# Cross-attention and rank-summed FFN on eight cores: transposes by DMA, half tiles in PSUM, and work moved to GpSimd

### Which function is being tuned?

```python
def _fp8_quant_dequant(t):
    scale = 448.0 / jnp.maximum(jnp.max(jnp.abs(t)), 1e-12)
    q = jnp.clip(t * scale, -448.0, 448.0).astype(jnp.float8_e4m3fn)
    return q.astype(jnp.float32) / scale

def reference(x, ctx, mask, factors, bias):        # x, ctx: (4, 1024, 1024) f32
    n = _layernorm(x)
    x = x + (einsum('bmk,bkn->bmn', _fp8_quant_dequant(n), _fp8_quant_dequant(ctx)) + mask)
    n = _layernorm(x)                              # factors: (8, 1024, 1024) f32
    return x + einsum('btd,rde->bte', n, factors) / math.sqrt(8) + bias
```

### What was edited?

- The normalised tile n is no longer transposed on TensorE. ScalarE writes it twice from `xo`: as f32 to `ps_t` (`norm`) and as f16 to SBUF (`high`); VectorE writes the f16 rest (`low`); one transposing DMA for each tile (`flip`, 512 KB, from SyncE) moves both halves, transposed, to `nT`. The source has three buffers.
- Token tile 2 is not taken along with tiles 0 and 1 any more; products 2 to 7 run whole, behind the chunks and ahead of the first FFN group.
- The quantising of the ctx tiles and of x tile 4 goes in halves of 512 columns, with the offset in `ps_t`. ScalarE scales ctx tile 0 (`lift` on VectorE before).
- GpSimd adds the two column halves of every odd x tile (`fold`), so that ScalarE's row sum of it reads 512 columns. GpSimd quantises x tile 7 too (VectorE before) and sums factor units 4 to 7 (VectorE before: 4, 5 and 6 alone, and unit 7 by GpSimd); VectorE sums unit 13.
- ScalarE issues the loads of factor units 12 to 15, inside its list.
- The x stream comes earlier than the ctx stream; the lists of all engines are reordered.

```diff
-STREAM = list('xxx' + 'cxx' * 3 + 'xcxx' + 'cxx' * 2 + 'c' * 10)
+STREAM = list('xxxx' + 'xxxc' * 4 + 'c' * 12)
...
-Q_POOL = [('x', t) for t in (0, 1, 2, 3, 5, 6)]
+Q_POOL = [('x', t) for t in (0, 1, 2, 3, 5, 6, 7)]
+Q_HALVES = [('x', 4)] + [('c', k) for k in range(KT)]
...
 SCALAR_ORDER
...
+    offset.x6 above.x5 floor.x5 above.x6 scale.x7 offsettop.c0 scaletop.c0 scaleend.c0 offsetend.c0 scale.c1
+    offsettop.c1 offsetend.c1 scale.c2 offsettop.c2 floor.x6 offsetend.c2 scale.c3 offsettop.c3 offsetend.c3
...
+    scale.c7 load.12 offsettop.c7 offsetend.c7 offset.x7 bound.00 above.x7 load.13 floor.x7 square.0 square.1
+    high.0 norm.0 high.1 square.2 norm.1 square.3 high.2 norm.2 bound.01 high.3 square.4 norm.3 fhigh.00
+    fhigh.01 high.4 norm.4 square.5 square.6 high.5 load.14 norm.5 square.7 high.6 norm.6 load.15 high.7 norm.7
...
 POOL_ORDER
...
+    floor.x0 round.x0 round.x1 less.x0 less.x1 round.x2 less.x2 round.x3 less.x3 round.x5 less.x5 mask.7
+    round.x6 less.x6 fours.4 twos.4 fours.5 ones.4 fours.6 twos.5 ones.5 twos.6 fours.7 ones.6 twos.7 ones.7
+    round.x7 fours.8 fours.9 twos.8 less.x7 fours.10 fours.11 way.1 twos.9 twos.10 bias.0 bias.1 twos.11 bias.2
...
 TENSOR_ORDER
...
-    sumb.1 third.0 chunk.0 chunk.1 third.1 third.2 suma.2 sumb.2 chunk.2 third.3 chunk.3 third.4 chunk.4 third.5
-    chunk.5 chunk.6 third.6 chunk.7 third.7 suma.3 product.3 turn.0 sumb.3 turn.1 product.4 turn.2 product.5
-    fmax.0 product.6 turn.3 second.00 second.01 turn.4 product.7 turn.5 second.02 second.03 turn.6 second.04
-    turn.7 second.05 fmax.1 second.07 second.06 second.15 second.13 second.11 second.10 second.16 second.14
+    sumb.1 chunktop.0 chunktop.1 chunkend.0 suma.2 chunktop.2 sumb.2 chunktop.3 chunkend.1 chunkend.2 chunkend.3
+    chunktop.4 suma.3 chunkend.4 chunktop.5 chunkend.5 sumb.3 chunkend.6 chunktop.6 chunktop.7 chunkend.7
+    product.2 product.3 product.4 product.5 fmax.0 product.6 product.7 second.00 second.01 second.02 second.03
+    second.04 second.05 fmax.1 second.07 second.06 second.15 second.13 second.11 second.10 second.16 second.14
     second.17 second.12
...
+SYNC_ORDER = """
+    load.0 load.1 load.2 load.3 load.4 load.5 load.6 load.7 load.8 load.9 load.10 flip.0 load.11 flip.1 flip.2
+    flip.3 flip.4 flip.5 store.0 flip.6 flip.7 store.1 store.2 store.3 store.4 store.5 store.6 store.7 store.8
+    store.9 store.10 store.11 store.12 store.13 store.14 store.15
+"""
...
+            def flip(t):
+                sp.wait_ge(lo_done, t + 1)
+                sp.dma_start_transpose(nT[:, t, :, :].rearrange("p s (k n) -> p (s k) n", k=KT),
+                                       halves(t).rearrange("p s n -> p (s n)")).then_inc(n_turned[t], 16)
...
+            def fold(c):
...
+                po.tensor_tensor(fold_slot(c), src[:, 0:H], src[:, H:D], ALU.add).then_inc(folded, 1)
...
             def norm(t):
                 act.wait_ge(scale_done, t + 1)
-                act.activation(nbuf[:, t % 2, :], xo[:, t, :], ACT.Identity, bias=ln_col(t, L_NMR),
+                if t >= 1:
+                    act.wait_ge(lo_done, t)
...
+                if t >= TOP_AFTER[0]:
+                    act.wait_ge(fmax_read, 1)
+                act.activation(ps_t[:, :], xo[:, t, :], ACT.Identity, bias=ln_col(t, L_NMR),
                                scale=ln_col(t, L_R)).then_inc(n_done, 1)
...
             def high_n(t):
-                act.wait_ge(nt_done, t + 1)
-                act.activation(nT[:, t, 0, :], ps_t[:, :], ACT.Copy).then_inc(hi_done, 1)
...
+                if t >= NB:
+                    act.wait_ge(n_turned[t - NB], 16)
+                act.activation(halves(t)[:, 0, :], xo[:, t, :], ACT.Identity, bias=ln_col(t, L_NMR),
+                               scale=ln_col(t, L_R)).then_inc(hi_done, 1)
...
             def low_n(t):
+                dve.wait_ge(n_done, t + 1)
                 dve.wait_ge(hi_done, t + 1)
-                dve.tensor_tensor(nT[:, t, 1, :], ps_t[:, :], nT[:, t, 0, :], ALU.subtract).then_inc(lo_done, 1)
+                dve.tensor_tensor(halves(t)[:, 1, :], ps_t[:, :], halves(t)[:, 0, :], ALU.subtract) \
+                    .then_inc(lo_done, 1)
...
             def ffn(cb, t):
                 g = FFN_SEQ.index((cb, t))
-                pe.wait_ge(lo_done, t + 1)
+                pe.wait_ge(n_turned[t], 16)
```

More of the change, by code:

```diff
@@ L8 @@
 from contextlib import ExitStack
+from functools import partial
 import numpy as np
@@ L72 @@
 SCALAR_ORDER = """
[L73 to L82, removed]
@@ L83 @@
-    fhigh.10 fhigh.11
+    sum.0 sum.1 dev.0 dev.1 sum.2 sum.3 dev.2 sum.4 dev.3 sum.5 sum.6 dev.4 sum.7 dev.5 dev.6 dev.7 sum.8 sd.0
+    sum.9 dev.8 dev.9 sum.10 sum.11 sum.12 dev.10 dev.11 dev.12 sum.13 sum.14 sum.15 dev.13 sum.16 dev.14 dev.15
+    sum.17 dev.16 dev.17 sum.18 sum.19 dev.18 dev.19 sum.20 sum.21 sum.22 dev.20 sum.23 dev.21 dev.22 dev.23
+    sum.24 dev.24 sum.25 dev.25 sum.26 sum.27 dev.26 dev.27 sum.28 sum.29 sum.30 dev.28 sum.31 dev.29 dev.30
+    dev.31 sroot.0 scale.x0 scale.x4 offsettop.x4 offset.x0 scale.x1 offset.x1 above.x1 floor.x1 scale.x2
@@ L84 @@
+    high.0 norm.0 high.1 square.2 norm.1 square.3 high.2 norm.2 bound.01 high.3 square.4 norm.3 fhigh.00
+    fhigh.01 high.4 norm.4 square.5 square.6 high.5 load.14 norm.5 square.7 high.6 norm.6 load.15 high.7 norm.7
+    bound.10 bound.11 fhigh.10 fhigh.11
 """
 VECTOR_ORDER = """
-    keep.0 peak.0 keep.1 peak.1 peak.2 peak.3 peak.4 ctx.0 peak.5 peak.6 root.0 peak.7 peak.8 take.0 peak.9
-    peak.10 take.1 peak.11 ctx.1 take.2 ctx.2 peak.12 peak.13 take.3 peak.14 take.4 peak.15 peak.16 ctx.3
@@ L88 @@
[L88 to L96, removed]
+    keep.0 keep.1 peak.0 peak.1 peak.2 peak.3 peak.4 peak.5 peak.6 peak.7 root.0 peak.8 peak.9 take.0 ctx.0
@@ new lines @@
+    take.1 peak.10 peak.11 peak.12 take.2 peak.13 peak.14 take.3 peak.15 peak.16 peak.17 ctx.1 take.4 peak.18
+    peak.19 peak.20 take.5 peak.21 peak.22 peak.23 ctx.2 take.6 peak.24 peak.25 peak.26 peak.27 take.7 ctx.3
+    peak.28 peak.29 peak.30 peak.31 xtop.0 ctx.4 xmax.0 ctx.5 xscale.0 ctx.6 ctx.7 ctx.8 ctx.9 ctx.10
+    roundtop.x4 roundend.x4 ctx.11 ctx.12 lesstop.x4 ctx.13 lessend.x4 ctx.14 ctx.15 ctx.16 ctop.0 cscale.0
+    alpha.0 roundtop.c0 lesstop.c0 roundend.c0 lessend.c0 roundtop.c1 lesstop.c1 roundend.c1 lessend.c1
@@ new lines @@
+    roundtop.c2 lesstop.c2 roundend.c2 lessend.c2 roundtop.c3 roundend.c3 lesstop.c3 lessend.c3 roundtop.c4
+    roundend.c4 lesstop.c4 lessend.c4 roundtop.c5 roundend.c5 lesstop.c5 lessend.c5 roundtop.c6 roundend.c6
+    lesstop.c6 lessend.c6 roundtop.c7 roundend.c7 lesstop.c7 lessend.c7 add.0 add.1 inverse.0 inverse.1 add.2
+    low.0 add.3 inverse.2 low.1 add.4 inverse.3 low.2 ftop.0 add.5 fscale.0 inverse.4 low.3 flow.00 flow.01
+    add.6 low.4 inverse.5 add.7 inverse.6 result.00 ranks.13 low.5 result.01 inverse.7 result.02 low.6 ranks.14
@@ L97 @@
+    result.03 low.7 twos.12 ranks.15 result.04 ftop.1 fscale.1 result.05 flow.10 flow.11 result.07 result.06
+    result.15 result.13 result.11 result.10 result.16 result.14 result.17 result.12
 """
 POOL_ORDER = """
-    xn.0 xn.1 xn.2 mask.0 xn.3 mask.1 xn.4 mask.2 xn.5 xn.6 mask.3 mask.4 xn.7 mask.5 mask.6 mask.7 floor.x0
-    round.x0 less.x0 round.x1 less.x1 round.x2 round.x3 less.x2 less.x3 round.x5 fours.7 less.x5 fours.8 fours.9
-    twos.7 round.x6 ones.7 less.x6 fours.10 fours.11 fours.12 way.1 fours.13 way.9 bias.0 twos.8 bias.1 twos.9
@@ L102 @@
-    twos.10 bias.2 bias.3 ones.10 ones.9 twos.11 ones.11 ones.8 bias.4 ones.13 ones.12 bias.5 bias.6 bias.7
-    way.2 way.3
+    fold.1 fold.3 fold.5 fold.7 fold.9 fold.11 xn.0 xn.1 xn.2 fold.13 fold.15 xn.3 fold.17 mask.0 fold.19 xn.4
+    fold.21 mask.1 xn.5 fold.23 fold.25 mask.2 xn.6 mask.4 fold.27 xn.7 fold.29 fold.31 mask.3 mask.5 mask.6
+    floor.x0 round.x0 round.x1 less.x0 less.x1 round.x2 less.x2 round.x3 less.x3 round.x5 less.x5 mask.7
+    round.x6 less.x6 fours.4 twos.4 fours.5 ones.4 fours.6 twos.5 ones.5 twos.6 fours.7 ones.6 twos.7 ones.7
@@ L104 @@
+    round.x7 fours.8 fours.9 twos.8 less.x7 fours.10 fours.11 way.1 twos.9 twos.10 bias.0 bias.1 twos.11 bias.2
+    ones.10 ones.9 ones.11 ones.8 bias.3 fours.12 ones.12 bias.4 bias.5 bias.6 bias.7 way.2 way.3
 """
@@ L129 @@
 SUMS_POOL = [int(w.split('.')[1]) for w in at(POOL_ORDER, ('ones',))]
+FOLDED = [int(w.split('.')[1]) for w in at(POOL_ORDER, ('fold',))]
 FOURS = [int(w.split('.')[1]) for w in at(POOL_ORDER, ('fours',))]
@@ L132 @@
 TWOS_POOL = [int(w.split('.')[1]) for w in at(POOL_ORDER, ('twos',))]
+Q_ACT = [(w[6], int(w[7:])) for w in at(SCALAR_ORDER, ('scale',))]
+Q_WHOLE = [(w[7], int(w[8:])) for w in at(SCALAR_ORDER, ('offset',))]
 def run_order(order, steps):
@@ L171, in build @@
         ND = 5
+        XD = 3
         dscr = sb("dscr", [P, ND, D], F32)
@@ L174, in build, with halves @@
         nbuf = sb("nbuf", [P, 2, D], F32)
+        NB = 3
+        def halves(t):
```

(134 more changed lines are left out.)

92 lines of the change are left out of this document (51 added, 41 removed).

### What did one profiled run look like?

The page is one execution under the profiler, slowest core; times in us unless marked ns, Lnnn a source line. Parts: engine busy times, 40 slices in busy tenths (PEclk is TensorE's granted clock), DMA queues, the critical chain, the costliest instruction groups (busy, mean ns, idle before and its releaser), DMA issues.

```text
span 210.3 us, 2218 instructions; the slowest of 8 cores (208.5 to 210.3 us)
## 1 busy us (share of the span) xinstructions
PE 116.9 (56%) x714; PEld 85.7 (41%) x714; DVE 163.1 (78%) x209; ACT 152.7 (73%) x225; POOL 96.8 (46%) x65
## 2 busy tenths in 40 slices
PE   5400006336133000000019999997989999999994
PEld 2000005225022000000017774554448688888883
DVE  0258757998989999799989998799999899651111
ACT  2499999997999995499829999698988556600000
POOL 1000038954991000099980001999966998800000
PEclk9999999999999999999999999999999999999999
DMA  4999999999999999999999999756995001111111
GB/s 126 271 310 332 340 352 343 330 343 343 332 344 338 338 358 360 316 351 330 293 327 351 330 343 341 229 213 203 251 309 242 28 25 45 58 52 53 50 50 53
DMA packets 9376, 52.59 MB, mean 250 GB/s; under 512 B 1042, under 2 KB 3090, under 8 KB 3348
## 3 DMA queue, kind: packets, MB, share of 16 engines
q1 hardware_dynamic: 9364, 52.44, 74.7%
HBM read 50.34 MB, written 2.10 MB: 249 GB/s over the span
## 4 chain that ended last, share of the span: by engine, by line
PE 38%; DVE 37%; DMA 17%; issue 3%; SPq 2%; ACT 1%; POOL 1%; DVEq 0%; ACTq 0%
PE ps_f L912 20%; DVE sqm L618 11%; DMA stage<-x_rest 10%; DVE cmx L613 9%; DMA f_hi<-fac 7%; PE ps_f L839 6%; PE ps_att L833 5%; PE ps_t L795 5%; DVE xnT L641 4%; DVE f_lo L733 3%; DVE xo L708 3%; PE ps_t L833 2%; DVE xnT L725 1%; DVE f_lo L771 1%; SPq L361 1%
## 5 line engine op out<-in xcount | busy, mean ns | idle before, releaser
L795 PE MATMUL ps_t<-ident,nbuf 128*128 128x128 f32 x128 | 24.0, 349 | 43.9 <-POOL nbuf L412 27.7
L912 PE MATMUL ps_f<-f_hi,xnT 128*128 128x256 f16 x256 | 42.9, 273 | 0.4 <-DVE f_lo L771 0.3
L795 PEld LDWEIGHTS ps_t<-ident,nbuf 128*128 128x128 f32 x128 | 19.6, 182 | 50.2 <-POOL nbuf L412 31.5
L912 PE MATMUL ps_f<-f_lo,xnT 128*128 128x256 f16 x128 | 34.9, 273 | 0.0
L618 DVE TENSOR_REDUCE sqm<-ps_att 128x1 f32<-128x1024 f32 x22 | 26.0, 1217 | 6.4 <-ACT ps_att L502 6.4
L912 PEld LDWEIGHTS ps_f<-f_hi,xnT 128*128 128x128 f16 x256 | 25.0, 98 | 3.7 <-issue 0.8
L833 PE MATMUL ps_att<-wq,xqT 128*128 128x512 bf16 x112 | 26.0, 379 | 0.8 <-DVE xo L708 0.8
L412 POOL TENSOR_SCALAR nbuf<-xo,ra,ta 128x1024 f32<-128x1024 f32 x8 | 9.5, 1194 | 34.4 <-DVE ta L637 28.4
L820 PE MATMUL ps_t<-ident,sc 128*128 128x128 f32 x4 | 1.5, 367 | 41.5 <-DVE sc L646 22.3
L432 POOL TENSOR_TENSOR xnT<-xnT,dscr 128x1024 f32<-128x1024 f32 x6 | 14.4, 2413 | 21.0 <-ACT dscr L515 20.9
L779 DVE SCALAR_TENSOR_TENSOR xo<-ps_f,sc,xo 128x256 f32<-128x256 f32 x16 | 7.6, 481 | 17.5 <-PE ps_f L912 17.4
(11 more groups left out here) (129 smaller groups left out, 323.6 us busy)
## 6 DMA issues: line engine op xcount, KB each, us to landing
stage<-x_rest SPq DMA_DIRECT2D x9, 1024.0 KB, 20.3
stage<-fac SPq DMA_DIRECT2D x8, 1024.0 KB, 15.9
stage<-c_rest SPq DMA_DIRECT2D x7, 1024.0 KB, 11.2
ctxo<-fac SPq DMA_DIRECT2D x6, 1024.0 KB, 8.9
xo<-x_own SPq DMA_DIRECT2D x4, 1024.0 KB, 11.3
ctxo<-c_own SPq DMA_DIRECT2D x4, 1024.0 KB, 25.9
wq<-c_rest SPq DMA_DIRECT2D x4, 1024.0 KB, 11.0
wq<-x_rest SPq DMA_DIRECT2D x3, 1024.0 KB, 33.5
```

The source lines that it names most:

```text
L795: last = pe.transpose(dst[:, k * P:(k + 1) * P], src[:, k * P:(k + 1) * P], ident[:, :])
L912: last = pe.matmul(dst, nT[:, t, s, k * P:(k + 1) * P], ff[:, cb, k, :], start=(k == 0 and i == 0), stop=(k == KT - 1 and i == len(parts) ...
```

### How long did it take before?

| | |
|---|---|
| time, median of 2 runs | 213.28 us (212.94 to 213.61) |
| the profiled execution: time, span | 212.06 us, 210.3 us |
| spans of the 8 cores, granted TensorE clock | 208.5 to 210.3 us, 0.998 to 1.000 |
| busy over the span: PE, DVE, ACT, POOL | 116.9, 163.1, 152.7, 96.8 us |
| 0 to 130 us: PE, DVE, ACT, POOL busy; DMA | 42.1, 108.0, 110.9, 48.6 us; 0.97 busy, 325 GB/s |
| 160 to 190 us: PE, DVE, ACT, POOL busy; DMA | 29.8, 24.4, 15.8, 20.2 us; 0.13 busy |
| L795 PE, f32 transposes of n and of x, 128 of 128x128 | 24.0 us busy |
| L833 PE, attention matmuls, 112 of 128x512 | 26.0 us busy |
| L912 PE, FFN matmuls, 384 of 128x256 | 77.8 us busy |
| L389 loads of factor units, 1024 KB each | 8.9 to 17.3 us to landing |

### What was predicted before the run?

TensorE was taken as the whole chain after the last chunk: 134 us plus 63 for products and FFN groups plus 4 of waits gives 201; result and store add 2.6, measuring 3: 206.6, taken as 206 us (200.5 to 213).

### Did it help?

New time over old: 1.0165, so slower.

The changed kernel takes 215.87 us (median of 11 runs, 214.96 to 217.61), the kernel before 212.24 us (10 runs): a ratio of 1.0165, 95% interval 1.0134 to 1.0197. The change makes it slower, by less than 2%. In some executions the cores of a die run at a lower granted clock and the time is some per cent longer; the times compared here are of executions without that, unless the text gives a clock.

What follows compares the result with a forecast made beforehand.

Steps and rivals of the forecast that it cites:

- End of the chunks at 134 us, bound by the ctx stream: Before product 2: the last chunk hardly moves from 133.6 us, its start hanging on the ctx stream; put at 134 us.
- half tiles: VectorE's quantising of ctx tiles: 0.7 us per half against 1.18 whole, so 32 take 22.4 us from about 109.5.
- Six products in 20.7 us, product 7 about 2 us late for x tile 7 on GpSimd: TensorE after the chunks: six products at 3.45 us; GpSimd ends near 153 us, product 7 wants it at 151.
- 16 FFN groups at 2.64 us: TensorE's last stretch, after the products: 16 groups at 2.64 us each, 42.3 us in all.
- 2 us for late transposed tiles or factors: Allowance in TensorE's work after the last chunk: 2 us of waiting for late transposed tiles or factors.
- The measured time lies 3 us above the span: Final step from profiled span to measured time: 3 us added, giving 206.6 us, taken as 206.
- The strongest other way: Transposing DMAs queue behind factor loads, eight of 8 us from 140 to 204 us; about 218 us; slower had chance 0.14.

### Why was the prediction wrong?

The forecast was 206 us (200.5 to 213), with 0.68 for faster by over 2%; measured were 215.87 us against 212.24, slower by 1.65%. The main cause of the measured outcome: with nothing but the FFN left on TensorE, its groups wait for transposed tiles, directly or through buffers that come free only when a tile lands. The transposes land 4.3 to 11.1 us after issue, against 4.3 to 6.0 us with the late factor loads cut to 8 KB, so what lies above 6 us comes from sharing the DMA engines with 1 MB loads. On the slowest core it costs 8.1 us of idle time and 3.3 us of halved clock in the last 54 us. With those loads cut, which brings the transposes and the factor sums forward alike, the kernel took 210.17 us, 5.7 us less. Close behind the tiles stands a second limit: the last ten groups wait for the maximum of the second half of the factors, and VectorE had that ready at 181.1 us, no earlier than before (180.7 us).

- **End of the chunks at 134 us, bound by the ctx stream.** Right within a microsecond: they ended at 133.1 us, and TensorE began product 2 at 134.47 us, after 1.34 us of waiting for VectorE that the forecast didn't have. The DMA engines were 0.97 busy up to 130 us as before, and the last ctx maximum began at 105.85 us (106.03 before). The reordered stream, the folds on GpSimd and the halves in PSUM together moved the end of this stage by 0.5 us; half tiles took 0.64 us each, the estimate was 0.7.
- **Six products in 20.7 us, product 7 about 2 us late for x tile 7 on GpSimd.** The products ended at 156.0 us, forecast 156.7, but not by that path. GpSimd had x tile 7 ready at 150.0 us, not 153, and product 7 waited for nothing; 1.34 us ahead of product 2 and 0.4 us for the maximum of the first half of the factors stand in the place of the 2 us. That the sum fits is in part luck.
- **16 FFN groups at 2.64 us.** Right for the group itself (2.62 us at full clock).
- **"2 us for late transposed tiles or factors".** This is the step that failed. The term measured 2.2 us ahead of the first group (a wait for the factors' split, as forecast) and 12.3 us more from there to the last matmul: 8.1 us idle, 3.3 us through the clock, the rest small. It was set without a row for the new DMA. It left out that the new order sends transposes and late factor loads over the DMA engines at once: they were 0.93 and 0.88 busy from 160 to 170 and from 170 to 180 us, where before they were 0.12 and 0.15 busy. Transposes and stores alone keep them busy too (0.55 and 0.90 in the same stretches with the loads cut to 8 KB), and then still land in 4.3 to 6.0 us. And the forecast left out that the new order leaves TensorE no other work to fill a gap with. The kernel before had product 7 and four transposes between its FFN groups.
- **No term for the maximum of the second half of the factors.** It has to be spread behind the sixth FFN group. The kernel before did that at 180.78 us without a wait, as it had 7.4 us of other work between those groups. The changed kernel would have been there at about 173.9 us with all tiles on time (158.2 us and six groups), but VectorE had the maximum ready only at 181.1 us, having waited for the load of unit 15 up to 177.3 us. From the maximum on the ten remaining groups take 27 to 28 us in either kernel and in those with plain copies (from 182.9 us) and with light loads (from 177.37 us, after a wait of 2.35 us for it). So, as an estimate from these rows, tiles on time would have gained 3.8 us on the slowest core (184.93 less 181.1) and no more, unless VectorE's list and the load of unit 15 came forward with them. On cores 0 and 1 of the same execution TensorE waited 1.07 and 0.54 us for the maximum. The work taken off TensorE lay ahead of a value that came no earlier.
- **"The measured time lies 3 us above the span".** A misreading: that sets the median of two executions, 213.28 us, against the span of one that took 212.06 us. The difference is 1.8 us, before and after. It made the forecast 1.2 us too high and hid as much of the miss.
- **The strongest other way: eight transposes of 8 us each, one after another, 218 us.** Near in kind: the transposes did land late behind factor loads, with a median of 7.5 us. But they overlapped, the last was there at 185.9 us and not at 204, so that 218 lies near the measured time is luck. Their own price is the smaller part. With plain copies of the same bytes in their place the kernel took 213.31 us, 2.6 us less, and a copy issued next to two factor loads still landed after 10.85 us and left TensorE idle for 5.03 us.

The Trainium skill, "Advanced Engine Details and Errata", section X-Bar Transpose (TRN2), says that transposing DMAs are as fast as regular ones. Here the best landing of 512 KB was 4.3 us for a transpose and 2.9 us for a copy, and the measurement decides: at this size the transpose is the slower one, by 1.4 us. The Trainium skill, "DMA: Bandwidth & Descriptors", section Queues, rings and completion order, says that SyncE and ScalarE each own a row of rings on the same 16 DMA engines, which serve the rows in turn. The traces agree in so far as a load from ScalarE's queue delays a transpose from SyncE's: 10.9 us for tile 5, with both loads from ScalarE, against 4.3 to 6.0 us with the late loads cut to 8 KB.

The runs corrected two things on the way. First, the late issue of two factor loads by ScalarE (164 and 170 us) looked like a plain mistake of order. Issuing them at about 140 us made no core faster: the first transpose then landed after 14.1 us, ScalarE waited 6.9 us for its buffer, and the FFN began 5 to 6 us later. With a third factor load ahead of that transpose too it landed after 16.3 us, and the FFN began at 166.69 us. The traffic has to go somewhere, and the place next to tile 0's transpose is worse than that next to tile 5's, since three buffers tie ScalarE's whole list, the factors' split with it, to the landing of tile 0. Second, with the transposes put back on TensorE and the other lists nearly as changed the kernel took 226 us, so the change cannot be mended by taking out the DMA alone.

With light late loads the slowest core's last matmul ended at 205.6 us, forecast 201. The FFN began at 157.5 us there, 1.2 us ahead of the forecast, and took 48.1 us and not 42.3: 3.7 us idle, 2.35 of it the wait for the factor maximum, about 1.7 us through a clock of 0.66 for 5 us, the rest not taken apart. Open is how the 5.7 us between that kernel and the changed one divide between tiles and factor sums. No kernel was tried that spreads the maximum two groups later, or one that keeps the old order of products with DMA transposes.

### What carries over to other kernels?

Moving work off the busiest engine pays only if its results are still on time: ask when each result is due, what else uses the path it takes at that hour, and which work is left on the busy engine to fill a gap. Ask also which later value the engine must wait for all the same. A DMA of 512 KB that landed in 3 to 4 us at best took 8 to 16 us beside megabyte loads here, so a per-tile DMA in a tight chain wants its neighbours' traffic finished or thinned, and enough buffers that the engine feeding it doesn't stand still. Before you hoist a load to an idle hour, check whose landing it will meet there.

### What did the runs show of the hardware?

- A transposing DMA of 512 KB took 1.7 us of the issuing queue with light traffic beside it and up to 14.2 us with all loads early; a plain one of the same size took 0.46 to 0.53 us. What stands behind it in the queue waits too: the load of factor unit 11 was issued at 146.92 us, right behind the first transpose.
- With the eight transposes, 4.2 MB in all, the kernel moved 16,640 more packets than before, and 17,682 in all were under 512 bytes; with plain copies 1,170 were of that size. The DMA engines were 0.76 to 1.10 busy while moving 170 to 206 GB/s in all (150 to 190 us), against 0.97 busy at 326 GB/s for the loads.
- An idle time of 4.45 us of TensorE was followed by 3.4 us at half clock. After one of 8.80 us, with all loads early, the clock was 0.50 for 5.4 us and 0.81 from 180 us up to the end, so that ten FFN groups took 31.5 us and not 26.2. What brings the 0.81 is not shown. With loads 14 and 15 early, core 2 idled 7.94 us and had a clock of 1.00 from 170 us on, while core 7 idled 7.14 us and stayed at 0.81 to 0.82. The rows are of the kernel with all loads early:

```profile
158.30:166.60 8.30, 0.00 (x0) 0.00 (x0) 4.68 (x9) 7.65 (x9) 0.47 (x1) 0.72 0.84 157
166.60:172.00 5.40, 5.32 (x26) 3.69 (x27) 5.15 (x15) 5.33 (x9) 5.38 (x5) 0.50 0.81 119
...
187.70:200.00 12.30, 12.30 (x96) 10.21 (x94) 5.31 (x12) 2.19 (x2) 1.68 (x2) 0.81 0.19 64
```
